# Routed parts of the second layer's gate: pairing ahead of the next fetch, tanh behind the next exponentials, gating a step later

## The edit

On POOL `pair_parts(q)` goes ahead of `fetch_parts(q + 1)`, and each fetch goes ahead of the `add` that it followed. The table `SUMMED` puts six of the eight sums one to two steps earlier. On ACT the tanh stands one turn of the loop behind the sum's number, on DVE gate and multiply two. No instruction is added or taken out.

```
-SUMMED = [AT + after for after in (4, 8, 11, 15, 18, 22, 27, 30)]
+SUMMED = [AT + after for after in (4, 7, 10, 13, 16, 21, 26, 29)]
...
         fetch_parts(0)
         fetch_parts(1)
         pair_parts(0)
+        pair_parts(1)
         spread_sums(4, 0)
+        fetch_parts(2)
         add(0)
-        fetch_parts(2)
-        pair_parts(1)
         spread_sums(4, 1)
         spread_values(6)
+        pair_parts(2)
+        fetch_parts(3)
         add(1)
-        fetch_parts(3)
-        pair_parts(2)
-        add(2)
-        fetch_parts(4)
         spread_sums(5, 0)
         pair_parts(3)
+        fetch_parts(4)
+        add(2)
         spread_sums(5, 1)
+        pair_parts(4)
+        fetch_parts(5)
+        add(3)
         spread_values(7)
...
                     if g == SUMMED[q]:
                         sum_parts(q)
-                    if g == SUMMED[q] + 1:
+                    if g == SUMMED[q] + 2:
                         gate(q)
                         if q < BATCHES - 1:
                             multiply(q)
...
-                    if g == SUMMED[q]:
+                    if g == SUMMED[q] + 1:
                         gate(q)
```

More of the change, by code:

```diff
@@ L1632, in _ @@
         pair_parts(0)
+        pair_parts(1)
         spread_sums(4, 0)
+        fetch_parts(2)
         add(0)
-        fetch_parts(2)
-        pair_parts(1)
         spread_sums(4, 1)
         spread_values(6)
+        pair_parts(2)
+        fetch_parts(3)
         add(1)
-        fetch_parts(3)
-        pair_parts(2)
-        add(2)
-        fetch_parts(4)
         spread_sums(5, 0)
         pair_parts(3)
+        fetch_parts(4)
+        add(2)
         spread_sums(5, 1)
+        pair_parts(4)
+        fetch_parts(5)
+        add(3)
         spread_values(7)
-        add(3)
-        fetch_parts(5)
-        pair_parts(4)
+        fetch_parts(6)
+        pair_parts(5)
         add(4)
-        fetch_parts(6)
         spread_sums(6, 0)
-        pair_parts(5)
+        pair_parts(6)
+        spread_sums(6, 1)
+        fetch_parts(7)
         add(5)
-        fetch_parts(7)
-        spread_sums(6, 1)
-        pair_parts(6)
+        pair_parts(7)
+        spread_sums(7, 0)
         add(6)
-        spread_sums(7, 0)
-        pair_parts(7)
         spread_sums(7, 1)
```

## The program it belongs to

```
xn = layernorm(x)
s = causal attention of xn, 16 heads of 16 channels, softmax in float32, then Wo and bo
g = silu(routed + shared)     # routed: the 2 best of 8 experts for each token; shared: a ninth expert
x = x + s * g
```

## Baseline

| | |
|---|---|
| median of 3 runs | 1042.82 us (1042.74 to 1044.21) |
| the profiled execution, its own time | 1045.13 us |
| its span, first to last instruction | 1043.4 us |
| PE busy | 983.9 us, 94% of the span |
| DVE, ACT, POOL busy | 684.3, 563.2 and 401.4 us |
| mean granted TensorE clock | 0.982 of full speed |
| last four sequences, from 924 us on: PE, DVE, ACT, POOL busy | 103.7, 87.9, 61.9, 61.2 of 119 us |

### One profiled run, no edit

One profiled execution on the slowest core, in us unless ns is written; L12 is line 12 of the kernel. 1 busy time (PEld: TensorE's weight loads), 2 busy tenths in 40 slices (PEclk: granted clock), 3 DMA queues, 4 the chain that ended last, 5 costly groups with the idle time before them and its releaser, 6 DMA issues. The chain is left out here.

```text
span 1043.4 us, 22955 instructions
## 1 busy us (share of the span) xinstructions
PE 983.9 (94%) x7996; PEld 823.7 (79%) x7996; DVE 684.3 (66%) x1605; ACT 563.2 (54%) x1328; POOL 401.4 (38%) x407
## 2 busy tenths in 40 slices
PE   4999999999999999999999999988799799999897
PEld 3888888888888888888888888877666698876665
DVE  6866566656664665665655666788777555548877
ACT  7545455545554544554544554457568645555553
POOL 6425233323332432432432523674346600035652
PEclk9999999999999999999999999999989999979989
DMA  5500100100100100100010000020202245432220
GB/s 212 215 1 1 52 1 2 50 0 0 50 0 0 50 0 0 50 0 0 0 50 0 0 1 1 2 82 2 67 16 77 85 128 162 142 112 72 86 87 21
DMA packets 29036, 49.05 MB, mean 47 GB/s; under 512 B 3293, under 2 KB 23773, under 8 KB 28893
## 3 DMA queue, kind: packets, MB, share of 16 engines
q1 hardware_dynamic: 25899, 39.81, 11.4%
q0 software_dynamic: 3072, 8.39, 2.5%
HBM read 34.43 MB, written 18.87 MB: 51 GB/s over the span
## 5 line engine op out<-in xcount | busy, mean ns | idle before, releaser
L494 POOL TENSOR_TENSOR gated_lo<-gated,gated_hi 128x512 fp32r<-128x512 f32 x63 | 81.7, 1297 | 344.8 <-ACT gated_hi L629 344.8
L725 DVE SCALAR_TENSOR_TENSOR gated<-th,two 128x512 f32<-128x512 f32 x64 | 44.0, 688 | 121.1 <-ACT sq L634 116.8
L742 DVE TENSOR_TENSOR acc<-bank,acc 128x512 f32<-128x512 f32 x128 | 88.0, 689 | 44.4 <-PE bank L1103 42.6
L951 PE MATMUL bank<-xn_hi,w_hi 128*128 128x512 f32 x254 | 107.5, 423 | 1.0 <-ACT q L584 1.0
L705 DVE TENSOR_TENSOR aw<-two,decay 128x256 f32<-128x256 f32 x256 | 106.1, 414 | 1.0 <-PE two L1023 1.0
L951 PE MATMUL bank<-xn_lo,w_hi 128*128 128x512 f32 x254 | 100.7, 397 | 0.0
L951 PE MATMUL bank<-xn_hi,w_lo 128*128 128x512 f32 x254 | 100.5, 396 | 0.0
L1042 PE MATMUL two<-aw,v 128*64 128x256 f32 (+1 forms) x1024 | 97.3, 332 | 0.0
L712 DVE TENSOR_TENSOR q_lo<-q,q_hi 128x512 fp32r<-128x512 f32 x64 | 51.0, 798 | 67.7 <-ACT q_hi L588 67.7
L1042 PEld LDWEIGHTS two<-aw,v 128*64 128x64 f32 x1024 | 63.5, 137 | 27.0 <-DVE aw L706 0.2
L502 POOL TENSOR_TENSOR ssq<-ssq,sq 128x512 f32<-128x512 f32 x64 | 83.8, 1309 | 0.0
(11 more groups left out here) (287 smaller groups left out, 2894.6 us busy)
## 6 DMA issues: line engine op xcount, KB each, us to landing
w_stage<-in_w SPq DMA_DIRECT2D x16, 640.5 KB, 5.0
parts<-xs SPq DMA_DIRECT2D x28, 256.0 KB, 2.2
wqkv<-rows SPq DMA_DIRECT2D x20, 256.0 KB, 2.9
raw<-in_w SPq DMA_DIRECT2D x4, 768.0 KB, 5.1
x<-in_x SPq DMA_DIRECT2D x4, 512.0 KB, 6.0
yg<-parts SPq DMA_DIRECT2D x8, 256.0 KB, 2.8
out<-xo SPq DMA_DIRECT2D x7, 256.0 KB, 2.2
wqkv<-in_wqkv SPq DMA_DIRECT2D x1, 776.0 KB, 9.4
```

Source lines behind the costliest of these rows:

```text
L494: pool.tensor_tensor(gated_lo[:, s % 2, :], gated[:], gated_hi[:, s % 2, :].bitcast(F32), ALU.subtract).then_inc(gated_split, 1)
L742: dve.tensor_tensor(part, out[:], part, ALU.add).then_inc(acc_done, 1)
L951: last = pe.matmul(out, a[:, i, c, cols], b[:, c, toks], start=(c == 0 and a is w_hi and b is xn_hi), stop=(c == CH - 1 and a is w_lo))
```

## Expected

PE was taken to wait behind late DVE sum, tanh and exponentials. Stalls 4.7 plus clock 4.5, less 0.5 for gates and 0.5 for the first part, gave 8.2 us: 1042.8 to 1034.6 us, range 1031.3 to 1040.8.

## Timing with the edit

New time over old: 0.9949, so faster.

| | before | changed |
|---|---|---|
| median of 21 runs each | 1041.34 us | 1036.37 us |
| lowest to highest | 1037.78 to 1052.63 | 1032.86 to 1042.86 |
| profiled execution, its own time | 1045.13 us | 1042.86 us |
| its span | 1043.4 us | 1041.1 us |

The changed kernel is faster by 0.51%: ratio 0.9949, 95% interval 0.9931 to 0.9967. With the further runs the median of before is 1041.3 us in place of the 1042.8 of its first three. 8.2 us were forecast and 5.0 came.

A forecast was written before the change was run, and what follows sets the result against it.

The forecast's parts named there:

- What bounds the kernel: Late sum on DVE holds ACT's tanh, exponentials queue behind it, PE waits: 10.9 us idle before transposes.
- Step 45: PE's idle time ahead of step 45's transposes, 0.97 us, goes whole.
- Step 49: PE's idle time ahead of step 49's transposes, 1.65 us, goes whole; the 0.69 us ahead of step 48 stays.
- The clock behind 49: PE's clock stays up in steps 49 to 51, saving 0.84 and 0.56 us.
- Step 56: Ahead of step 56 the tanh's waiting goes: 1.0 of PE's 1.80 us idle.
- The clock behind 56: PE's clock stays up in steps 56 to 58, saving 2.19 and 0.95 us.
- Step 61: Sum and tanh leave the place between maxima and exponentials ahead of step 61, saving 1.1 us.
- Gates moved on DVE: Gate with multiplication, some 1.4 us, now precedes the next copy; loss 0.5 us at steps 60 to 62, bounds 0 to 4.2.
- Spread sums behind a fetch: Later fetch of q = 2 on POOL delays spread sums; PE loses 0 to 0.8 us in `turn_sums` of sequence 4.
- rival 2: DVE blocked by POOL: about three gates each wait for a whole POOL add, costing 3.8 us, 1038.4 us; chance 0.08.
- Rival 1: The clock still falls: slow stretches on PE stay, gain only 3.7 us, 1039.1 us; chance 0.18.
- Rivals 3 and 4: 3: stalls only move, 1041.8 us, chance 0.09; 4: late spread sums hold PE's `turn_sums`, slower, 1045.7 us, chance 0.07.

The follow-up runs named there:

- two guarded pairings: Changed kernel, with POOL's pairings of q = 2 and 4 also waiting for the multiplications of q = 1 and 3; ratio 0.9939 against the kernel before.
- the run with the memset: Changed kernel plus a POOL memset of a dead buffer, released with step 57's maxima; gate of q = 5 took 0.63 us, no ratio given.

## Looking back

### Why the prediction came out as it did

The direction and the range held; the size was 8.2 us for 5.0. The time itself, 1036.4 us against 1034.6, looks nearer than that by luck: the three runs of before that it started from lay 1.5 us above the later median. By its own terms, in the profiled executions:

- *What bounds the kernel*: right. A late sum, the tanh behind it, exponentials behind that. POOL's order alone moved next to nothing, and the earlier sums upon it did. Two readings in it were off without weight for the sum: seven of the eight sums come earlier, not six, and among the longest idle times one of 1.26 us ahead of step 63 is missing. It fell to 0.95.
- *Step 45*, 0.97 us: steps 44 to 45 got 1.03 shorter. But the gate of q = 1, held to 2.07 us, pushed `finish` back, and steps 43 to 44 got 0.43 longer; with that gate at 0.85 us (two guarded pairings) they take 3.99 us as before.
- *Step 49*, 1.65 us: failed, but only by what follows below. Steps 48 to 49 got 0.25 us longer (4.74 for 4.49). Where no gate was held there, with gates at their old steps or kept apart from POOL, they took 2.77 and 2.76 us, so the 1.65 were there to be had. And 47 to 48, which I had left as they were, got 0.42 longer; this is so with tanh and gates at their old steps as well, and not with POOL's order alone, so it goes with the earlier sum of q = 3.
- *The clock behind 49*, 1.4 us: nothing. Steps 49 to 51 take 8.46 us for 8.48. Where the wait at 49 was cut to 0.67 us or 0, the clock did not fall there.
- *Step 56*, 1.0 us: 1.11. *The clock behind 56*, 3.1 us: 2.99. *Step 61*, 1.1 us: 1.12.
- *Gates moved on DVE*, a loss of 0.5 us at 60 to 62: 0.49 at step 62, right where it was put. At q = 3 I took a gate with its multiplication for 1.4 us, hidden by PE's work; they took 3.66. **This is the step that failed**: the price of a gate, not its place. The row that priced it, 0.98 us beside POOL, was the hint, and I read it as a slowdown by 0.3. By its ends it was a full wait for a short rest: the one of POOL's adds that was running as the gate was issued ended at 983.60, 0.54 us ahead of the gate's 984.14.
- *Spread sums behind a fetch*, 0 to 0.8 us in `turn_sums`: 0.85 us of wait there; the first part as a whole, 32 to 43, came out 0.07 us shorter where I had a loss of 0.5.

That accounts for the 3.3 us between 8.2 and 4.9: 1.9 at step 49, 1.4 of clock behind it, 0.4 each at 43 to 44 and 47 to 48, less 0.6 in the first part and 0.3 ahead of step 63.

What took the place of the failed step is rival 2, to which I gave 0.08. I priced it as three times 1.27 us on PE's path, 4.4 us of gain left, which is near the 5.0 that came; it cost 2.3 us of DVE's time at q = 3 and 1.4 at q = 1, and through step 49 also the clock's 1.4. The Trainium skill, "SBUF — State Buffer", section "SBUF: two separate sides", states it outright, for a VectorE operation with two SBUF inputs against a GpSimd operation that reads SBUF: whichever of the two starts first has the pair "for the whole instruction; the other fully blocks". The traces agree for DVE as the one that waits, by ends 0.55 to 0.56 us apart in the cases shown and by 2.00 against 0.77 us with and without the pairing, and they agree that the one who came first is not held. A wait can be longer than one instruction of the other, as the sum of 3.85 us shows. Rival 1 (the clock still falls) came true by half, as a consequence. Rivals 3 and 4 did not.

### What to carry to other kernels

When work moves on POOL or DVE, lay their two timelines side by side and look where an operation of DVE with two inputs in SBUF would meet one of POOL that reads SBUF. Here such a meeting cost DVE, where it was the later one, about the rest of POOL's operation, and up to 3.2 us where POOL had several in a row (3.85 us for 0.68). Look at the ends: the wait stands inside the operation's duration, and no table of waits shows it. On the path that sets the pace such a meeting is worth a wait written into the other queue: guards and a little reordering on POOL, with no instruction changed on DVE, gave back 4.5 us in the profile here. And a wait of 1.6 to 1.9 us of PE ahead of a step's transposes was followed by a slow clock each time here, so its price was more than its length; one of 0.7 us never was.

### What the runs showed beside it

- The time from step 32 to step 37 has three values: 19.87 or 19.88 us in the first profiles of both kernels and in the run with the memset, 13.97 or 13.98 us in the second profiles of both and in seven of the variants, and 16.73 in the run with the table alone. Both kernels have the long and the short one, so it is not the change's doing. The timeline shows the transposes of step 34 at 1.49 us in the slow cases and 0.84 or 0.85 in the fast ones, behind the same idle time of 1.03 us. The 5.9 us between the first two are larger than the change, and could make up a good part of the 10 to 15 us over which runs of one kernel spread; the times of the runs by themselves do not show it. So single executions could not be compared by their time, and the count from step 37 was needed.
- Behind equal waits the clock did not always do the same: it fell behind 1.80 and 1.65 us, and behind 1.48 in one run, but not behind 1.49 ahead of step 61 in three. Shorter waits were no safety either: it fell behind the 1.03 us ahead of step 33 in four profiles of thirteen, and behind 1.22 ahead of step 40 in one. What decides between them is not shown here.
